# Routing of a mixture-of-experts block redone: picks on logits in two parts, ranks by TensorE, gates gathered per tile

**Trace summary.** The page is one execution under the profiler, slowest core; times in us unless marked ns, Lnnn a source line. Parts: engine busy times, 40 slices in busy tenths (PEclk is TensorE's granted clock), DMA queues, the critical chain, the costliest instruction groups (busy, mean ns, idle before and its releaser), DMA issues.

```text
span 506.6 us, 12240 instructions
## 1 busy us (share of the span) xinstructions
PE 422.2 (83%) x4064; PEld 378.5 (75%) x4065; DVE 248.6 (49%) x652; ACT 189.9 (37%) x557; POOL 217.0 (43%) x283
## 2 busy tenths in 40 slices
PE   5996567797767840289999999999999999999991
PEld 4885356576645730189999999999999999999990
DVE  1899998888899648832133223322332233223310
ACT  1003757887964310004432443344234423442330
POOL 1034835767432101931544354435444544454422
PEclk9998668999895655689999999999999999999996
DMA  8559800000009479000211221221212211212110
GB/s 316 164 155 408 334 4 3 1 5 5 1 3 319 138 183 321 24 22 23 41 25 31 36 36 30 37 41 33 31 25 41 35 26 38 41 35 31 23 19 0
DMA packets 25181, 39.08 MB, mean 77 GB/s; under 512 B 3228, under 2 KB 19228, under 8 KB 24892
## 3 DMA queue, kind: packets, MB, share of 16 engines
q1 hardware_dynamic: 18044, 29.85, 17.5%
q0 software_dynamic: 7104, 8.79, 10.5%
HBM read 30.63 MB, written 8.91 MB: 78 GB/s over the span
## 4 chain that ended last, share of the span: by engine, by line
PE 59%; DVE 9%; issue 2%; POOL 2%; DMA 1%; ACT 1%; POOLq 0%; DVEq 0%; ACTq 0%
PE PS L634 26%; PE PS L642 25%; PE PS L586 2%; PE PS L623 2%; POOL X L838 1%; PE PS L578 1%; DVE ST L897 1%; PE PS L567 1%; DMA XG<-normed_rows,SIDX 1%; PE PS L535 1%; DVE X L1183 1%; PE PS L476 1%; PE PS L606 1%; DMA out<-Y,SIDX 1%; DVE H L1078 0%
## 5 line engine op out<-in xcount | busy, mean ns | idle before, releaser
L634 PEld LDWEIGHTS PS<-XGT,H 128*128 128x128 f32 x1184 | 137.9, 192 | 3.4 <-issue 1.6
L634 PE MATMUL PS<-XGT,H 128*128 128x128 f32 x1184 | 138.3, 275 | 1.2 <-ACT XGT L752 1.2
L856 POOL DMA_INDIRECT out<-Y,SIDX x37 | 71.6, 1935 | 119.7 <-issue 98.9
L1202 DVE TENSOR_TENSOR Y<-PS,B 128x256 f32<-128x256 f32 x37 | 15.7, 424 | 161.8 <-PE PS L642 161.8
L752 ACT ACTIVATE XGT<-PS 128x256 f32<-128x256 f32 x37 | 14.2, 384 | 190.2 <-PE PS L623 190.2
L642 PE MATMUL PS<-W,HT 128*128 x304 | 68.8, 379 | 0.0
L642 PE MATMUL PS<-W,QI 128*128 x288 | 65.1, 379 | 0.0
L1210 DVE COPY H<-W 128x2048 f32 x37 | 45.4, 1228 | 36.0 <-PE PS L634 25.1
L642 PEld LDWEIGHTS PS<-W,HT 128*128 128x128 f32 x304 | 56.4, 190 | 6.9
L642 PEld LDWEIGHTS PS<-W,QI 128*128 128x128 f32 x288 | 53.3, 190 | 6.5
L847 POOL DMA_INDIRECT XG<-normed_rows,SIDX x37 | 38.5, 1042 | 30.0 <-POOL SIDX L844 30.0
(11 more groups left out here) (164 smaller groups left out, 516.5 us busy)
## 6 DMA issues: line engine op xcount, KB each, us to landing
W<-in_w SPq DMA_DIRECT2D x16, 1024.0 KB, 11.6
W<-in_xp SPq DMA_DIRECT2D x16, 320.0 KB, 2.9
normed_rows<-X SPq DMA_DIRECT2D x4, 512.0 KB, 4.9
out<-H SPq DMA_DIRECT2D x4, 480.0 KB, 7.6
W<-in_attn_w SPq DMA_DIRECT2D x1, 1024.0 KB, 8.3
B<-in_b SPq DMA_DIRECT2D x1, 1024.0 KB, 19.0
W<-in_wt SPq DMA_DIRECT2D x1, 640.0 KB, 4.2
XG<-normed_rows,SIDX POOLq DMA_INDIRECT x37, 2.8
```

The source lines that it names most:

```text
L634: last = mm(psH[u][half][:, h, :], WB[:, u, k, c:c + P], XGT[:, u, k, :], start=k == 0, stop=k == KC - 1)
L856: pool.indirect_dma_start(out_rows, bass.IndirectOffsetOnAxis(ap=SIDX[:, 1, u:u + 1], axis=0), Y[:, u, :], None, bounds_check=B * NP - 1, ...
```

**Timings so far.**

- median of 3 runs: 509.59 us (507.16 to 510.07)
- profiled execution: 508.41 us, span 506.6 us
- busy: PE, DVE, ACT, POOL: 422.2, 248.6, 189.9, 217.0 us
- chain that ended last: PE 59%, DVE 9%, issue 2%, POOL 2%
- PE busy in 180 to 195, 195 to 205, 205 to 210 us: 5.80, 0.00, 2.09 us, granted clock 0.50 in each
- PE busy in 215 to 218.3, 218.3 to 220 us: 3.19, 1.70 us, granted clock 0.52, 0.93
- PE busy in 300 to 400 us: 100.00 us, granted clock 1.00
- turns of two successive slot tiles in the loop begin at: 249.18, 256.43 us
- DMA share in 180 to 195, 195 to 205, 205 to 210 us: 0.93, 0.92, 0.00

**Reference program.**

```python
def _L0_ffn_ref(x, gate_w, gate_b, w1, b1, w2, b2):
    D, H, O, E, TOPK = (256, 1024, 256, 8, 2)
    ...
    x_flat = x.reshape(N, Dd)                    # 64 x 30 tokens of 256
    logits = x_flat @ gate_w.T + gate_b
    probs = jax.nn.softmax(logits * ROUTE_SCALE, axis=-1)
    topk_vals, topk_idx = jax.lax.top_k(probs, TOPK)
    dense_gate = jnp.zeros((N, E), probs.dtype).at[jnp.arange(N)[:, None], topk_idx].set(topk_vals)
    h = jax.nn.relu(jnp.einsum('nd,edh->neh', x_flat, w1) + b1)
    y = jnp.einsum('neh,eho->neo', h, w2) + b2
    out_flat = jnp.einsum('ne,neo->no', dense_gate, y)
    return out_flat.reshape(Bb, Ll, O)
...
h = h + _L0_ffn_ref(_layernorm(h, axis=-1), ...)
```

**Modification.** The picks are made on centred logits instead of probabilities, for tiles 0 to 11 and 12 to 15 apart. The prefix sums over tiles, which were VectorE steps, are now matmuls in bf16. ROW1 depends on a pick's rank alone; ScalarE makes 20 of its 32 blocks as relu(1 - 2 d^2), VectorE 12. The tables have three columns (filled, row, tile and which pick) instead of six; GpSimd makes none of them. Gates are turned by TensorE, stored to DRAM, and gathered for each slot tile by an added indirect DMA of GpSimd. A run of 20 matmuls on the identity is put ahead of the tables, and the one behind them is cut from 28 to 24. The first two gathers read their indices from TAKE directly. Declarations and constants, and removed lines that stand in the code above, are left out of the diff.

```diff
-WARM = 28
+WARM = 20, 24
+CUT = 12
...
         SLOTT = sb("SLOTT", [P, 2, TILES])
-        ET = sb("ET", [P, SLOT_TILES, E])
...
         psMean = PS[7][:, 276:276 + QT]
         psDev = PS[7][:, 280:280 + QT]
-        psL = PS[6][:, 256:256 + TILES * E]
+        psL = [PS[6][:, 256:256 + CUT * E], PS[4][:, 0:(TILES - CUT) * E]]
+        psCount = PS[0][0:CUT * E, 0:P]
+        psRank = [PS[1][:, 0:CUT * E], PS[3][:, 0:(TILES + 1 - CUT) * E]]
...
@@ -581,37 +616,63 @@
             def logits(t):
                 pe.wait_ge(s_misc_in, 48)
                 pe.wait_ge(s_x2T, t + 1)
-                bank("scores")
+                if t < CUT:
+                    bank("scores")
+                else:
+                    pe.wait_ge(s_v_spread, TILES)
+                at = psL[t // CUT][:, t % CUT * E:(t % CUT + 1) * E]
                 for k in range(KC):
-                    last = mm(psL[:, t * E:(t + 1) * E], XT[:, t % QT, k, :], GW[:, k, :], start=k == 0, stop=k == KC - 1)
+                    last = mm(at, XT[:, t % QT, k, :], GW[:, k, :], start=k == 0, stop=k == KC - 1)
                 last.then_inc(s_logits_made, 1)
             follow(PE_ORDER, {"d": batch_var, "s": scale_layouts, "mean": out_mean, "dev": out_dev, "oturn": turn_out, "out": project_out,
                               "rturn": turn_rows, "logit": logits,
...
             pe.wait_ge(s_picks, 1)
-            oh = R[:, 0, :, :].rearrange("p t e -> p (t e)")
-            mm(PS[1][:, 0:TILES * E], const(C_TRI, P), oh, start=True, stop=True).then_inc(s_ranked, 1)
-            mm(PS[2][:, 0:TILES * E], const(C_ONES, P), oh, start=True, stop=True).then_inc(s_ranked, 1)
...
-            n = 0
-            for k in range(2):
-                pe.wait_ge(s_row_hot, k + 1)
-                pe.wait_ge(s_tile_hot, k + 1)
-                pe.wait_ge(s_facts_hot, (k + 1) * (FACTS - POOL_FACTS - 1))
-                pe.wait_ge(s_pool_facts_hot, (k + 1) * POOL_FACTS)
-                for t in range(TILES):
-                    last = mm(PS[3][:, 0:FACTS * SLOT_TILES], ROW1[:, k, t, :], TILE1[:, :, k, t, :],
-                              start=n == 0, stop=n == 2 * TILES - 1)
-                    n += 1
-            last.then_inc(s_tables_made, 1)
-            for n in range(WARM):
-                last = mm(PS[6][:, 0:P], const(C_IDENT, P), const(C_IDENT, P), start=n == 0, stop=n == WARM - 1)
-            last.then_inc(s_warmed, 1)
+            mm(psCount, ohb[0], ONESB, start=True, stop=True).then_inc(s_counted, 1)
+            pe.wait_ge(s_h_new, TILES)
+            mm(psRank[0], TRIB, ohb[0], start=True, stop=False)
+            pe.wait_ge(s_counts, 1)
+            mm(psRank[0], CNT[0:CUT * E, :], PASTB[0:CUT * E, 0:CUT * E], start=False, stop=True).then_inc(s_ranked, 1)
+            mm(psRank[1], CNT[0:CUT * E, :], PASTB[0:CUT * E, CUT * E:(TILES + 1) * E], start=True, stop=False)
+            pe.wait_ge(s_picks, 2)
+            mm(psRank[1][:, 0:(TILES - CUT) * E], TRIB, ohb[1], start=False, stop=False)
+            for t in range(CUT, TILES):
+                past = TILES - t
+                last = mm(psRank[1].rearrange("p (t e) -> p t e", e=E)[:, t + 1 - CUT:, :], ONESB,
+                          OHB[:, t, :].unsqueeze(1).to_broadcast([P, past, E]), start=False, stop=t == TILES - 1)
+            last.then_inc(s_ranked, 1)
...
+            def keep_warm(count):
+                for n in range(count):
+                    last = mm(PS[6][:, 0:P], const(C_IDENT, P), const(C_IDENT, P), start=n == 0, stop=n == count - 1)
+                last.then_inc(s_warmed, 1)
+            keep_warm(WARM[0])
+            def tables(k, tiles):
+                for t in tiles:
+                    n = (k, t)
+                    last = mm(psTables, ROW1[:, k, t, :], TILE1[:, :, k, t, :], start=n == (0, CUT), stop=n == (1, 7))
+                return last
+            pe.wait_ge(s_tile_hot, 3)
+            pe.wait_ge(s_row_hot, 1)
+            tables(0, range(CUT, TILES))
+            pe.wait_ge(s_row_hot_act, 1)
+            tables(0, range(CUT))
+            pe.wait_ge(s_tile_hot, 6)
+            tables(1, range(CUT, TILES))
+            pe.wait_ge(s_row_hot, 2)
+            tables(1, range(8, CUT))
+            pe.wait_ge(s_row_hot_act, 2)
+            tables(1, range(8)).then_inc(s_tables_made, 1)
+            pe.wait_ge(s_gates_made, 1)
+            nc.tensor.transpose(psGates, GATE[:, :, :].rearrange("p k t -> p (k t)"), const(C_IDENT, P)).then_inc(s_gates_turned, 1)
+            keep_warm(WARM[1])
             def expert(t):
                 return pe.value_load(EI[0:1, bass.ds(t, 1)], min_val=0, max_val=E - 1)
...
@@ -743,8 +805,35 @@
                                "oint": to_int_range(s_o_to_int, s_o_to_int_done, QT - POOL_TILES),
                                "oturn": take_turned_out, "rturn": take_turned_rows,
                                **tile_steps(qk=take_qk, turn=turned, probs=take_probs, exp=exps, v=spread_v)})
-            act.wait_ge(s_logits_centred, 1)
-            nc.scalar.activation(R[:, 1, :, :], R[:, 2, :, :], ACT.Exp).then_inc(s_logits_exp, 1)
+            act.wait_ge(s_o_made, TILES)
+            for dst, src in ((TRIB, const(C_TRI, P)), (ONESB, const(C_ONES, P)), (PASTB, const(C_TILES_PAST, (TILES + 1) * E))):
+                last = nc.scalar.activation(dst, src, ACT.Copy)
+            last.then_inc(s_bf16_made, 1)
+            act.wait_ge(s_counted, 1)
+            nc.scalar.activation(CNT[0:CUT * E, :], psCount, ACT.Copy).then_inc(s_counts, 1)
+            act.wait_ge(s_logits_centred, 2)
+            nc.scalar.activation(R[:, 0, :, :], R[:, 2, :, :], ACT.Exp).then_inc(s_logits_exp, 1)
+            act.wait_ge(s_second_known, 2)
+            nc.scalar.activation(SM[:, 4, :], SM[:, 3, :], ACT.Exp).then_inc(s_logits_exp, 1)
+            def row_hot(n, k, tiles):
+                for t in tiles:
+                    last = nc.scalar.activation(ROW1[:, k, t, :], const(C_ROWS_DOWN, P), ACT.Square, scale=-1.0, bias=NROW[:, k, t:t + 1])
+                last.then_inc(s_row_squared, 1)
+                act.wait_ge(s_row_squared, n)
+                part = ROW1[:, k, tiles.start:tiles.stop, :]
+                nc.scalar.activation(part, part, ACT.Relu, scale=-2.0, bias=const(C_ONES, 1)).then_inc(s_row_hot_act, 1)
+            act.wait_ge(s_rows_known, 1)
+            act.wait_ge(s_o_turned, TILES)
+            row_hot(1, 0, range(CUT))
+            row_hot(2, 1, range(8))
+            act.wait_ge(s_logits_made, TILES)
+            act.wait_ge(s_gates_turned, 1)
+            nc.scalar.activation(GATET, psGates, ACT.Copy).then_inc(s_gates_taken, 1)
+            act.wait_ge(s_gates_taken, 1)
+            act.dma_start(gates.rearrange("(r c) o -> r (c o)", c=P), GATET).then_inc(s_gates_out, 16)
             def take_x(t, u):
                 act.wait_ge(s_xg_turned, t + 1)
...
@@ -831,51 +920,59 @@
             follow(POOL_ORDER, {**roots, "oroot": inverse_root("batch2"), "oint": to_int_range, "xroot": inverse_root("row2"),
                                 **tile_steps(mask=mask_pool, centre=centre)})
...
+            def index(t, u, of):
+                return TAKE[:, t, of:of + 1] if isinstance(t, int) and t < 2 else SIDX[:, u, of:of + 1]
+            def gather(t, u, i):
...
+                if not (isinstance(t, int) and t < 2):
+                    pool.wait_ge(s_xg_turned, t - 1)
+                    pool.wait_ge(s_gate_in[u], 16 * i)
+                    pool.sem_inc(s_pool_waits, 1)
+                    pool.tensor_copy(SIDX[:, u, 0:2], TAKE[:, bass.ds(t, 1), :].rearrange("p o f -> p (o f)")).then_inc(s_take_idx, 1)
+                    pool.wait_ge(s_take_idx, t - 1)
+                    pool.sem_inc(s_pool_waits, 1)
+                pool.indirect_dma_start(XG[:, u, :], None, xs, bass.IndirectOffsetOnAxis(ap=index(t, u, 0), axis=0)).then_inc(s_xg_in[u], 16)
+            def gather_gate(t, u):
+                pool.indirect_dma_start(SG[:, u:u + 1], None, gates, bass.IndirectOffsetOnAxis(ap=index(t, u, 1), axis=0)).then_inc(s_gate_in[u], 16)
             def give(t, u):
-                pool.tensor_copy(SIDX[:, 1, u:u + 1], GIVE[:, bass.ds(t, 1)]).then_inc(s_give_idx, 1)
+                pool.tensor_copy(SIDX[:, u, 2:3], GIVE[:, bass.ds(t, 1)]).then_inc(s_give_idx, 1)
                 pool.wait_ge(s_give_idx, t + 1)
...
                 pool.wait_ge(s_y_ready, t + 1)
                 free(pool, s_y_added, 16 * t)
                 pool.sem_inc(s_pool_waits, 1)
...
+                pool.indirect_dma_start(out_rows, bass.IndirectOffsetOnAxis(ap=SIDX[:, u, 2:3], axis=0), Y[:, u, :],
                                         None, bounds_check=B * NP - 1, oob_is_err=False,
                                         compute_op=ALU.add).then_inc(s_y_added, 16)
+            pool.wait_ge(s_take_known, 1)
+            pool.wait_ge(s_rows_out, 16 * (TILES // QT))
+            gather(0, 0, 0)
+            gather(1, 1, 0)
```

(235 more changed lines are left out.)

23 lines of the change are left out of this document (removed).

**Predicted.** The prediction took a serial routing chain, then TensorE at 7.25 us a tile, to bound the kernel. It summed 509.6 - 20 (routing) + 0.5 (loaded DMA) to about 490 us, 8 in 10 between 486.5 and 497.

**Outcome.** Change in run time: +5.3%.

The changed kernel takes 535.0 us (median of 4 runs, 533.67 to 537.79) against 508.54 us before (4 runs): a ratio of 1.0527, 95% interval 1.0471 to 1.0583. The profiled execution has a span of 533.4 us, against 506.6. The forecast was 490 us. Of the four executions of the last kernel of the experiments, one (555.64 us) was in a slower state and is left out of its numbers.

The account below looks back on a forecast made before the run.

Parts of the forecast that it names:

- The routing would save 20 us: Last router logits to first gathered tile: without GpSimd products and prefix steps, first rows land 20 us earlier.
- The forecast for the first landing: End of the new routing chain: index ready at 201.1 us, first gather takes 4.2 us, landing near 205.5.
- GpSimd's two passes of products: Old routing: two passes of GpSimd products of 6.43 us were said to lie on the serial chain.
- The chain would end with the first gather: End of routing: the serial chain from the last logits ends when the first gathered rows land.
- loaded DMA would cost it about half a microsecond: First gather: W2 arrives until nearly 205 us, so the gather may meet loaded DMA; 0.5 us allowed.
- The loop would keep its 7.25 us: Loop over slot tiles: TensorE stays busy at 7.25 us a tile despite GpSimd's added gather.
- the gate gather adds only 1 to 1.3 us: GpSimd in the loop: one more indirect gather a tile, about 1.0 us plus some issue time.
- the row gather had 2.2 us to spare: Loop: row gather starts 251.18, lands in about 3 us, tile turned at 256.43; 2.2 us spare for the addition.
- The strongest way to the other side: Loop: gate gather at 2.8 us instead of 1.2 makes GpSimd pace 7.85 us, 512 us total; any slower kernel 0.02.

Follow-up runs that it names:

- the last kernel of the experiments: Kernel before the change plus one 4-byte-a-row gather per slot tile, with the gate gather's place and wait; routing and gates untouched: 549.78 us, ratio 1.0808.

**Why the prediction was wrong.**

The main cause of the 5% loss is one wait on GpSimd, which costs 43 us. In each turn of the loop over slot tiles, the copy of the next indices overwrites the index that the gate gather issued just before it still reads, and so waits until that gather has landed. With the wait taken off that place and all gate gathers kept, the kernel took 492.15 us instead of 535.0. The same wait put into the old kernel, with its old routing, raised it from 508.4 to 549.8 us.

- **The routing would save 20 us, by the prices of single VectorE, TensorE and DMA rows: right.** Between the last logits and the first turned tile the kernel needed 40.4 us and needs 20.8. The forecast for the first landing was 205.5 us in the old time scale; the profiled kernel's routing began 1.7 us later, and its first turn is at 207.5. The runs without the wait and without gate gathers had this stage at 21.0 and 20.7 us, from their first step at 184.43 and 184.28 to the turn at 205.39 and 205.03. One reading in it was wrong, though no term of the sum used it: of GpSimd's two passes of products only one, 6.43 us, lay on the old chain; the other ran beside VectorE's own products.
- **The chain would end with the first gather, and loaded DMA would cost it about half a microsecond: about right, but not the only end.** It landed 4.8 us after its issue, against 3.98 before, 0.8 us more; the DMA share was 1.08 in 200 to 205 us, where the old gather met 0.00 to 0.13. No run takes that load away. The prediction did not mention TensorE's 24 matmuls on the identity behind the tables: they ran from 201.25 to 207.52 us, and the first turn followed at 207.48, so an earlier landing alone would not have brought the turn forward.
- **The loop would keep its 7.25 us, as the gate gather adds only 1 to 1.3 us and the row gather had 2.2 us to spare: this is the step that failed.** The gather's own time on GpSimd was as forecast, 0.31 + 0.99 = 1.3 us. What was put at nothing is what the engine does behind it: it waits for the landing, 1.77 us on average and up to 2.4. The copy of the next indices waits for the gate gather that stands just before it in the program's order, not for one that is a whole tile old. That makes 0.31 + 0.99 + 1.77 = 3.07 us added, where about 2.2 us were free, and the turns came 8.54 us apart instead of 7.25.
- **The strongest way to the other side was named: right in its mechanism, too small in its size.** The prediction said that 2.8 us a tile of GpSimd time and waits for the gate gather, instead of 1.2, would make GpSimd pace the loop at 7.85 us and take the kernel to 512 us. GpSimd did pace it. The addition was 3.07 us, and the rest of its cycle 8.54 - 3.07 = 5.47 us, not the 7.85 - 2.8 = 5.05 of that sum: 13 of its 37 copies of the store's index took over 1 us instead of 0.19, and some stores ran longer. The 1.29 us a tile that this makes over 7.25, in 34 turns, are 44 of the 44.7 us that the loop lost. The prediction gave a slower kernel a chance of 0.02.

The added transfers by themselves are nearly free: with them, but without the wait, 492.15 us; without them 489.58. The traces show where they lie, not why: from the first to the 37th turn TensorE takes 259.2 us with them and 255.6 without, as nine turns come 0.15 to 0.65 us late. In the kernel with them the weight loads of the output layer's matmuls wait 3.1 us, in 8 turns; in the one without them they have no such wait.

The record of an indirect DMA on GpSimd ends long before its data are there: in the kernel after, the gate gather at 404.08 us is shown with 0.99 us and the copy that waits for it starts at 407.13, 3.05 us behind its issue. The Trainium skill states this in "Perfetto Trace Analysis", section "Summary: the profiler window per engine type": what is reported for such a transfer is the making of its descriptors, and the movement is hidden. The trace agrees. The Trainium skill's page "DMA: Bandwidth & Descriptors", section "Anatomy of one DMA — SWDGE (gpsimd) path", gives a fixed cost of about 2.0 us a transfer, most of it the confirmation of the write. Here a gather of 4 bytes a row took 0.99 + 1.77 = 2.8 us on average from issue to release, more than that, of which 1.77 lie behind the record.

**What to carry to other kernels.**

When a transfer is added to an engine's queue, list every wait that follows it in that queue's order, and ask of each buffer who read it last: a wait for the transfer just issued puts its whole landing, here 1.8 us a tile, onto that engine's cycle, though what the transfer brings may be needed much later. Sum the cycle of the engine with its waits, and not its busy time alone; GpSimd was busy 54.5 of 100 us when it paced the loop. If such a wait is needed, put the overwrite where the earlier transfer has long landed, which here took one more 0.2 us copy and gave back 43 us.

**What the runs showed of the hardware that was not expected.**

Some of GpSimd's one-column copies took 1.06 us or more instead of 0.19. In the kernel after:

```profile
366.21 1.27 DVE L1321 COPY H<-W 128x2048 f32 x1 [0.98 <-PE PS L695]
366.46 1.06 POOL L942 COPY SIDX<-GIVE 128x1 uint32 x1
...
400.96 0.19 POOL L942 COPY SIDX<-GIVE 128x1 uint32 x1
...
401.04 1.23 DVE L1321 COPY H<-W 128x2048 f32 x1 [0.98 <-PE PS L695]
```

The long one starts after VectorE's copy of 2048 elements and ends with it (367.48 and 367.52 us); the short one was ahead of it. The Trainium skill, "SBUF — State Buffer", section "Who interferes with whom", says that VectorE and GpSimd share a port pair, which whichever starts first, GpSimd or a copy of VectorE in a two-port mode, holds for its whole instruction. The end of the long copy agrees with that; no run takes VectorE's copy away to test it. In GpSimd's cycle it shows: the copies of the next indices at 364.50 and 373.01 are 8.5 us apart, and those at 407.13 and 414.95, with a short copy between them and about the same wait for the gather (1.62 against 1.57 us), 7.8.
